# Attention and LoRA layer: the product with the values issued for four octets at a time, the projected rows written over the residual tile

## The edit

The product with the values is issued for a whole half batch (four octets, 64 matmuls) in every eighth step, at `t = 13 + 8h`, in place of one octet in every second step. For this `probT` becomes a ring of nine quads in place of two octets, `prob` has six buffers in place of seven, the product has one bank in place of two, and the scores have four in place of three. The copies out of the product's bank move: ScalarE's to step 14 + 8h (was 13 + 8h), VectorE's to step 15 + 8h (was 16 + 8h). The result of the output projection is written over the residual tile `xb`, so the load of the next residual into that tile waits until the store from it has landed.

```diff
-            NP = 7
+            NP = 6
             prob = [sb(f"prob{i}", [P, 4, P], F32, st) for i in range(NP)]
-            probT = [sb(f"probT{i}", [P, OCT, P], F32, st) for i in range(2)]
+            NPT = 9
+            probT = [sb(f"probT{i}", [P, 4, P], F32, st) for i in range(NPT)]
...
-            x2 = [sb(f"x2_{i}", [P, D], F32, st) for i in range(2)]
-            NSC = 3
-            sc_bank, pt_bank, pv_bank, o_bank = banks[0:NSC], banks[3:5], banks[5:7], banks[7]
+            NSC = 4
+            sc_bank, pt_bank, pv_bank, o_bank = banks[0:NSC], banks[4:6], banks[6], banks[7]
...
-            T_LAG, PV_LAG, EV_AT, O_AT = 5, 8, 16, 26
+            T_LAG, PV_AT, EV_AT, O_AT = 5, 13, 15, 26
-            def oct_in_pv(t):
-                o = (t - PV_LAG) // 2
-                return o if t >= PV_LAG and t % 2 == 0 and o < OCTS else None
+            def half_in_pv(t):
+                h = (t - PV_AT) // 8
+                return h if t >= PV_AT and (t - PV_AT) % 8 == 0 and h < 2 * NB else None
...
                 def load_v(b):
                     if b >= 2:
-                        sp.wait_ge(s_pv, NOCT * (b - 1))
+                        sp.wait_ge(s_pv, 2 * (b - 1))
...
                 def store_x2(b):
                     sp.wait_ge(s_x2, 2 * b + 2)
-                    sp.dma_start(x_mid[b * P:(b + 1) * P, :], x2[b % 2][:]).then_inc(s_x2st[b % 2], 16)
+                    sp.dma_start(x_mid[b * P:(b + 1) * P, :], xb[b % 2][:]).then_inc(s_x2st[b % 2], 16)
                 def load_xb(b):
+                    if b >= 2:
+                        sp.wait_ge(s_x2st[b % 2], 16 * (b // 2))
                     sp.dma_start(xb[b % 2][:], x_t[b * P:(b + 1) * P, :]).then_inc(s_xb[b % 2], 16)
...
-                    if oct_in_pv(t) is not None:
-                        o = oct_in_pv(t)
-                        b, h = o // NOCT, o // 4
-                        pe.wait_ge(s_ptc, 2 * o + 2)
-                        if o % NOCT == 0:
+                    if half_in_pv(t) is not None:
+                        h = half_in_pv(t)
+                        b = h // 2
+                        pe.wait_ge(s_ptc, 8 * h + 8)
+                        if h % 2 == 0:
                             pe.wait_ge(s_v[b % 2], 16 * (b // 2 + 1))
-                        if o % 4 == 0 and h >= 2:
-                            pe.wait_ge(s_olo, h - 1)
-                        for a in range(2):
-                            for p in range(4):
-                                last = pe.matmul(
-                                    pv_bank[h % 2][32 * p:32 * p + 32, (o % 4) * P:(o % 4 + 1) * P],
-                                    v_in[b % 2][:, 4 * (o % NOCT) + p, a, :], probT[o % 2][:, 2 * p + a, :],
-                                    start=(a == 0), stop=(a == 1), skip_group_check=True)
+                        if h:
+                            pe.wait_ge(s_olo, h)
+                        for o in range(4 * h, 4 * h + 4):
+                            for a in range(2):
+                                for p in range(4):
+                                    last = pe.matmul(
+                                        pv_bank[32 * p:32 * p + 32, (o % 4) * P:(o % 4 + 1) * P],
+                                        v_in[b % 2][:, 4 * (o % NOCT) + p, a, :], probT[(2 * o + p // 2) % NPT][:, 2 * (p % 2) + a, :],
+                                        start=(a == 0), stop=(a == 1), skip_group_check=True)
                         last.then_inc(s_pv, 1)
...
-                    if half_in_ev(t + 3) is not None:
-                        h = half_in_ev(t + 3)
+                    if half_in_ev(t + 1) is not None:
+                        h = half_in_ev(t + 1)
                         b = h // 2
-                        act.wait_ge(s_pv, 4 * h + 4)
+                        act.wait_ge(s_pv, h + 1)
...
-                        if half == 0 and b >= 2:
-                            dve.wait_ge(s_x2st[b % 2], 16 * (b // 2))
-                        dve.scalar_tensor_tensor(out=x2[b % 2][:, cols], in0=out_bank(b, half)[:], scalar=gates[:, 0:1],
+                        dve.scalar_tensor_tensor(out=xb[b % 2][:, cols], in0=out_bank(b, half)[:], scalar=gates[:, 0:1],
                                                  in1=xb[b % 2][:, cols], op0=ALU.mult, op1=ALU.add).then_inc(s_x2, 1)
...
-                        if u // 2 >= 2:
-                            dve.wait_ge(s_pv, u // 2 - 1)
-                        dve.tensor_copy(probT[u // 2 % 2][:, 4 * (u % 2):4 * (u % 2) + 4, :].rearrange("p a b -> p (a b)"),
+                        if u >= NPT:
+                            dve.wait_ge(s_pv, (u - NPT) // 8 + 1)
+                        dve.tensor_copy(probT[u % NPT][:].rearrange("p a b -> p (a b)"),
```

More of the change, by code:

```diff
@@ L838, in _ @@
                     if i == 0:
-                        sp.wait_ge(s_pv, NOCT * (NB - 1))
+                        sp.wait_ge(s_pv, 2 * (NB - 1))
                     load_first(i)
-                sp.wait_ge(s_pv, NOCT * NB)
+                sp.wait_ge(s_pv, 2 * NB)
                 sp.dma_start(raw_d[0][0:NE, 0:NK], lora_keys).then_inc(s_raw_d[0], 16)
@@ L922, in _ @@
                         act.activation(oT_hi[b % 2][:, 4 * (h % 2):4 * (h % 2) + 4, :].rearrange("p a b -> p (a b)"),
-                                       pv_bank[h % 2][:], ACT.Copy).then_inc(s_ohi, 1)
+                                       pv_bank[:], ACT.Copy).then_inc(s_ohi, 1)
                     if chunk_in_dn(t) is not None:
@@ L965, in _ @@
                         dve.wait_ge(s_ohi, h + 1)
-                        dve.tensor_tensor(oT_lo[b % 2][:, part, :].rearrange("p a b -> p (a b)"), pv_bank[h % 2][:],
+                        dve.tensor_tensor(oT_lo[b % 2][:, part, :].rearrange("p a b -> p (a b)"), pv_bank[:],
                                           oT_hi[b % 2][:, part, :].rearrange("p a b -> p (a b)").bitcast(F32),
```

## The computation

```python
q, k, v = (interfere(proj(y, W, b)) for y, W, b in ((layernorm(x), Wq, bq), (ctx, Wk, bk), (ctx, Wv, bv)))
scores = einsum('bhqdm,bhkdm->bhqkm', q, k) / sqrt(16)
weights = softmax(scores, axis=3)
out = einsum('bhqkm,bhkdm->bhqdm', weights, v)      # the product with the values
x = x + tanh(g_xattn[0]) * (out.reshape(b, s, dm) @ Wo.T + bo)
x = x + tanh(g_ffn[0]) * ffn(layernorm(x))
```

## Where the time went without the edit

| what | value |
|---|---|
| median time | 1519.8 us |
| the profiled execution's own time | 1522.79 us |
| its span | 1521.0 us |
| mean granted clock of TensorE | 0.985 |
| PE busy, whole span | 1459.5 us (96%) |
| DVE, ACT, POOL busy | 749.9, 590.9, 316.7 us |

### Profiler output for the unedited kernel

The page is one execution under the profiler, slowest core; times in us unless marked ns, Lnnn a source line. Parts: engine busy times, 40 slices in busy tenths (PEclk is TensorE's granted clock), DMA queues, the critical chain, the costliest instruction groups (busy, mean ns, idle before and its releaser), DMA issues. The chain is left out here.

```text
span 1521.0 us, 25116 instructions
## 1 busy us (share of the span) xinstructions
PE 1459.5 (96%) x9236; PEld 1212.4 (80%) x9236; DVE 749.9 (49%) x1647; ACT 590.9 (39%) x2456; POOL 316.7 (21%) x304
## 2 busy tenths in 40 slices
PE   7999999999999999679999999999979999999998
PEld 7887887878888888558888887888767888888887
DVE  5322121121554453278888888888865515333210
ACT  3310111111222224589988888888724011110100
POOL 0000000000000000068776676666600000000000
PEclk9999999999999999889999999999989999999999
DMA  5653443434455555588968768868561211211101
GB/s 181 194 179 125 133 147 122 151 118 145 166 163 177 173 186 164 179 211 200 229 163 206 190 161 208 189 161 217 146 235 42 83 70 56 84 42 70 56 28 56
DMA packets 169093, 220.81 MB, mean 145 GB/s; under 512 B 19692, under 2 KB 118028, under 8 KB 166924
## 3 DMA queue, kind: packets, MB, share of 16 engines
q1 hardware_dynamic: 168972, 219.22, 48.8%
HBM read 135.28 MB, written 83.89 MB: 144 GB/s over the span
## 5 line engine op out<-in xcount | busy, mean ns | idle before, releaser
L913 ACT ACTIVATE prob<-bank,negmax 128x128 f32<-128x128 f32 x1024 | 361.5, 411 | 53.5 <-DVE negmax L946 50.6
L982 POOL TENSOR_TENSOR prob<-prob,rec 128x512 f32<-128x512 f32 x256 | 266.3, 1041 | 142.0 <-DVE rec L954 141.8
L913 ACT ACTIVATION_READ_ACCUMULATOR prob<-bank,negmax 128x1 f32 x1024 | 236.6, 250 | 0.0
L946 DVE TENSOR_REDUCE negmax<-bank 128x4 f32<-128x512 f32 x256 | 176.4, 689 | 73.7 <-PE bank L860 71.2
L542 DVE SCALAR_TENSOR_TENSOR stage_lo<-bank,bias_mixed,stage_hi 128x512 fp32r<-128x512 f32 x64 | 48.1, 751 | 249.0 <-ACT stage_hi L544 249.0
L960 DVE COPY probT<-bank 128x512 f32<-128x512 f32 x256 | 169.7, 663 | 1.3 <-PE bank L869 0.9
L179 PE MATMUL bank<-place_a,w_hi 128*128 128x512 f32 x384 | 151.3, 394 | 6.3 <-DVE place_a L172 6.3
L869 PE MATMUL bank<-ident,prob 128*128 128x128 f32 x1024 | 155.4, 274 | 0.0
L181 PE MATMUL bank<-place_a,w_lo 128*128 128x512 f32 x384 | 149.7, 390 | 0.0
L180 PE MATMUL bank<-place_a,w_hi 128*128 128x512 f32 x384 | 149.4, 389 | 0.0
L544 ACT ACTIVATE stage_hi<-bank,bias_mixed 128x512 fp32r<-128x512 f32 x64 | 44.0, 688 | 240.5 <-PE bank L181 232.6
(11 more groups left out here) (172 smaller groups left out, 2701.8 us busy)
## 6 DMA issues: line engine op xcount, KB each, us to landing
k_in<-k_stack SPq DMA_DIRECT2D x192, 96.0 KB, 4.3
k_stack<-stage_hi SPq DMA_DIRECT2D x64, 256.0 KB
v_pad<-v_out SPq DMA_DIRECT2D x32, 512.0 KB, 3.1
q_stack<-stage_hi SPq DMA_DIRECT2D x64, 256.0 KB
v_place<-v_pad SPq DMA_DIRECT2D x16, 1024.0 KB, 8.2
v_place<-x_mid SPq DMA_DIRECT2D x30, 512.0 KB, 3.8
first_q<-q_stack SPq DMA_DIRECT2D x64, 192.0 KB, 4.4
q_in<-q_stack SPq DMA_DIRECT2D x64, 192.0 KB, 4.3
```

The source lines that it names most:

```text
L913: last = act.activation(prob[t % NP][:, j, :], sc_bank[t % NSC][:, j * P:(j + 1) * P], ACT.Exp, bias=negmax[:, t % NS, j:j + 1], accum_out ...
L946: dve.tensor_reduce(negmax[:, t % NS, :], sc_bank[t % NSC][:].rearrange("p (j k) -> p j k", j=4), AX.X, ALU.max, negate=True).then_inc(s_m ...
L982: pool.tensor_tensor(prob[t % NP][:], prob[t % NP][:], rec[:, t % NS, :].unsqueeze(2).to_broadcast([P, 4, P]), ALU.mult).then_inc(s_norm, 1)
```

## A guess before measuring

The prediction took TensorE to bound the attention stage and summed 1519.8 - 33 + 15 + 9 = 1511 us, then took 1508 us, range 1490 to 1526, with 0.87 for within 2%.

## Measured

The edit cost 0.55% of the run time.

The changed kernel takes 1527.1 us (median of 11 runs, 1524.9 to 1534.0) against 1519.8 us (10 runs): a ratio of 1.0055, 95% interval 1.0040 to 1.0071. It is slower, by 7 us. The profiled execution has a span of 1524.0 us (before 1521.0), at the same granted clock of 0.985.

What follows compares the result with a forecast made beforehand.

Steps and rivals of the forecast that it cites:

- The limit: Attention stage: TensorE, busy 100 of 100 us at full clock, is the limit; only its order of work and waits count.
- The gain of the grouping: Product with the values: four octets pay the 0.35 us change into 32-column tiles and back once, saving 33 us.
- the wait for the one output bank: Output projection: its next half waits until DVE empties the one bank, some 0.5 us, 30 times, costing 15 us.
- the new buffers: Ring of nine probT buffers and four score banks: should cost nothing, as DVE and ACT have 15% idle.
- The loads behind the store: Shared residual and result tile: the DMA queue stands still 3.0 us per store; 0.7 us on 13 batches, 9 us.
- The way named for a slower kernel: Key loads behind the store come 3 us late in each batch: 39 us in place of 9, giving 1541 us.

## Looking back

### Why the prediction was wrong

The prediction was 1508 us (1490 to 1526), a gain of 12 us; the kernel took 1527.1 us, 7 us more than before. Both mechanisms that cost time were ones that it named; the largest term had half its size, because it left out that VectorE itself would come later.

**The limit was read rightly.** TensorE busy 100 of 100 us meant that only its order of work and its waits count. Take for each group of matmuls how much later than usual it starts behind the group ahead of it, summed from 700 to 1090 us. Over the kernels with the grouping the time goes with this sum: with 1.6 us (1.1 scores, 0.3 output projection, 0.2 block) the kernel took 1495.9 us, with 35.0 us (5.0, 29.9, 0.1) 1527.1 us.

**The gain of the grouping was right.** Predicted were 33 us, from 0.35 us per change into 32-column tiles and back. Measured: the block of four octets costs 2.06 us where four single ones cost 3.08 us, so 1.02 us per half batch, 0.34 us per change, 32.6 us over 32. The whole stretch bears it out: from 700 to 1080 us eight steps took 14.15 us before, 14.43 us in the changed kernel and 13.13 us in the one of 1495.9 us. In the trace before, the turn into the tiles showed as a start 0.17 us late (0.53 us behind the transposes, where full-width matmuls follow after 0.36 us), which leaves 0.17 us for the turn out of them. The Trainium skill, TensorEngine Tiling (Array Packing), Key Properties, says that changing the tiling mode, not just the tile, drains the engine; the trace agrees, as each turn costs time while 16 more matmuls inside the block, spread over its tiles, cost 0.43 us with no such gap. The 32.6 us were not reached end to end: that fastest kernel is 23.9 us below the one before. By the traces it took 28.6 us less from the first transposes to the last (414.5 against 443.1 us), and 3.2 us more from there to the end (425.9 against 422.7 us), where its output projection finishes three steps later. What keeps 28.6 from 32.6 us lies mostly at the start of the attention, where TensorE waits for other engines in both kernels and is not the limit: in the first 24 steps two blocks (4.2 us) stand for eleven single octets (8.5 us), and 0.9 us was saved in place of 4.3.

**The failed step: the wait for the one output bank.** The prediction put "some 0.5 us, 30 times: 15 us" on the fact that the next half of the output projection may start only when VectorE has added the residual out of the bank. Measured: the first matmul of a half starts 1.47 us behind the transposes instead of 0.36 us, 1.11 us late, 29 times: 32 us. This is the main cause of the outcome; it takes back all that the grouping brings. The proof is one edit: in a kernel with the residual's store issued behind the second octet of the next batch and its load behind the third, which by itself took 1526.0 us, the output projection was started three steps later, so that its change of half falls into the step with the block of 64 matmuls. The block then covers the residual (VectorE done at 874.30, TensorE busy with the block until 875.74), and the kernel took 1495.9 us: 30.1 us less.

**Why it was double.** The prediction counted from where the matmul would be ready (841.09) to the end of the addition (841.55), 0.46 us. Two things came on top: 0.15 us from the end of the addition to the start of the matmul (828.03 to 828.18), and 0.49 us because VectorE begins the addition later; with these it is 1.10 us. The 0.46 us was read from a schedule in which every second step held a product of 0.77 us, and VectorE could catch up in each: it reached the residual 0.56 us after the start of the last output matmul. Grouping takes these pauses out of seven steps and puts them into the eighth: from 700 to 1090 us VectorE waited for scores 57.6 us in 112 pieces of at most 0.8 us before, and 60.2 us in 33 pieces of up to 2.1 us after. It works without a gap over the steps ahead of the residual, which it reaches 1.05 us after. With the residual moved ahead of one copy on VectorE, these late starts fell from 29.9 to 15.3 us: half of the wait is the addition with its signals, half is VectorE's place in its own order. That kernel took 1519.8 us, 7 us less, as late keys grew from 5.0 to 12.1 us. The prediction's reason for putting the new buffers at nothing, that VectorE and ScalarE "have 15% idle", has the same flaw: the idle time was an average, and after the change it lay where it did not help the hand-over. The buffers themselves did cost next to nothing there, with the block 0.1 us late in all.

**The loads behind the store.** Predicted were 9 us, from the sync engine standing still for 3.0 us until the store from the shared tile has landed. It stands still for 2.3 us each time (23.0 us in 10 loads), and keys come late for 5.0 us in all; with the residual's load issued behind the next octet's keys, that was 0.5 us and the kernel took 1523.6 us, some 4 us less; with store and load both moved further back, 1.8 us of late keys stood and the kernel took 1526.0 us, 1 us less. Writing the projected rows over the residual tile in the kernel before, with single octets, took 1521.7 us and was not told from it. So this term was too large, and it showed only together with the grouping. The Trainium skill, DMA: Bandwidth & Descriptors, Two DMAs through the same engine are not ordered, says that the completion semaphore is what orders a dependent DMA; this kernel waits for it on the issuing engine, and 2.3 us of standing still each time are its price in this trace.

**The sum, with the measured terms.** 1519.8 - 33 + 32 + 5 = 1524 us, against 1527.1 us measured. The rest lies at the start of the attention, where TensorE is not the limit: in the first 24 steps the changed kernel saved 0.7 us, while the term of 33 counts 4.3 us for them. The prediction's own sum gave 1511 us, and it took 1508 without a reason. The way named for a slower kernel, keys 3 us late in each batch, was not what happened.

**Taking away the wait alone did not bring it back.** With a second output bank, taken from the four of the scores, the late starts of the output projection went from 29.9 to 0.4 us, and the kernel still took 1525.1 us: late keys grew from 5.0 to 22.6 us, and the block waited 7.1 us for VectorE's copies. The likely reading is that the loads and VectorE had caught up while TensorE waited for the bank. With the residual's store and load moved behind the second and third octets of the next batch as well, two banks took 1509.2 us: late keys 3.1 us, but the block 12.1 us late, as VectorE has not yet caught up when the block needs its last copy. With the output projection three steps later both are gone, at one bank (1.1 and 0.2 us). What a bank less for the scores costs in these two kernels was not tried. Open is how much of the late keys with two banks lies in the sync engine's standing still and how much in the burst of residual, values and keys behind it; with two banks and the residual's load behind the next octet's keys the kernel took 1515.3 us, and 13.1 us of the 22.6 remained. Open too is the grouping without the rows written over the residual tile, which was not run.

### What to carry to other kernels

When work is grouped, look not only at what the group saves but at what the single pieces had been covering. Where a single buffer is handed back and forth in a fixed step (here a bank that one engine fills and another empties), a piece of other work in that very step hides the hand-over. Count how late the emptying comes from the new rhythm of the engine that does it, not from an average share of idle time. Put the group into the step in which the hand-over takes place. And a wait that is taken away shows the next one: judge two such edits together.

### What the runs showed of the hardware

- Turning from full 128-column matmuls to 32-column tiles and back costs TensorE 0.34 us per round trip at full clock: 16 such matmuls between full ones cost 0.77 us, 64 cost 2.06 us, so one more group of 16 costs 0.43 us.
- A store of 512 KB landed 2.6 to 4.0 us after its issue (medians of the ten kernels, 700 to 1000 us): 3.0 before, 2.6 with the load of the same tile waiting right behind it, 3.9 and 4.0 in the two kernels where store and load were moved and the output projection was not.
